# Interleaving the last QK passes with the first attention units, and two reorderings in the linear-attention part

## The diff under test

Only QK passes 8 to 11 stay ahead of the attention. Passes 12 to 15 use banks 4 and 5 in place of 0 to 3 and stand between the scores and maximum passes of units 0 to 2, on TensorE, ScalarE and VectorE alike. The four subtractions that make the low parts of the centred layer-1 weights go from VectorE to GpSimd, two ahead of its first unit and two ahead of its third. The centring of `wsg` comes earlier on VectorE. In layer 1, GpSimd no longer multiplies K with the token scale `bc`; VectorE multiplies V (in PSUM) with it and then sums with K. `ZR(0)` stands ahead of `PHI(12)`.

```diff
--- before.py
+++ after.py
@@ -212,6 +212,10 @@
             else:
                 eng.wait_ge(plo, g + 1 - sum(u < g for u in LO_DVE))
 
+        def qk_bank(p):
+
+            return p if p < 8 else p % 4 if p < 12 else 4 + p % 2
+
         def tr_bank(h):
 
             return 0 if h == 0 else 5
@@ -342,7 +346,7 @@
             group_var(7, gm, 0, CT, g1_var_in, 1, g1_var)
 
             def qk_dst(p):
-                return 2 * (p // 4) + (p // 2) % 2, PS[:, p if p < 8 else p % 4, :]
+                return 2 * (p // 4) + (p // 2) % 2, PS[:, qk_bank(p), :]
 
             def QK(p):
 
@@ -350,7 +354,13 @@
                 if p % 4 == 0:
                     pe.wait_ge(wp_hi, p // 4 + 1)
                     pe.wait_ge(wpr_lo, p // 4)
-                pe.wait_ge(qk_lo, p - 3 if p >= 12 else p - 7)
+                if p < 12:
+                    pe.wait_ge(qk_lo, p - 7)
+                elif p < 14:
+                    pe.wait_ge(v_lo, 8)
+                    pe.wait_ge(ws_ok, CT)
+                else:
+                    pe.wait_ge(qk_lo, p - 1)
                 for c in range(CT):
                     ins = mm3(dst, wqh[:, w, c, :], wql[:, w, c, :], xh[:, c, half(p % 2)], xl[:, c, half(p % 2)], c == 0, c == CT - 1)
                 ins.then_inc(qk_mm, 1)
@@ -422,7 +432,9 @@
                 pe.wait_ge(mx_red, 8 * h + 8)
                 if h == 0:
                     pe.wait_ge(c_in, 16 * 4)
-                elif h > 1:
+                elif h == 1:
+                    pe.wait_ge(qk_lo, 4 * PAIRS)
+                else:
                     pe.wait_ge(y_ok, 2 * h - 2)
                 pe.transpose(PS[0:TT, tr_bank(h), 0:P], mx[:, h % 2, :], ident[:]).then_inc(mt_ps, 1)
 
@@ -451,25 +463,24 @@
 
             pe.wait_ge(f7_in, 2)
             pe.wait_ge(m_row, 1)
-            for p in range(8, 4 * PAIRS):
+            for p in range(8, 12):
                 QK(p)
+                if p == 8:
+
+                    pe.wait_ge(memsets, 4)
+                    pe.wait_ge(sign_ok, 1)
+                    pe.wait_ge(v_lo, 7)
+                    for c in range(CT):
+                        ins = pe.matmul(PS[:, 4, :], cmean[:], wsg[:, c, :], start=c == 0, stop=c == CT - 1)
+                    ins.then_inc(cs_mm, 1)
                 if p == 10:
 
-                    pe.wait_ge(memsets, 4)
                     pe.wait_ge(s_lo, 1)
                     pe.wait_ge(mx_red, MX_AHEAD)
                     for i in range(2):
                         for s in (wsum_h, wsum_l):
                             ins = pe.matmul(PS[:, 6 + i, :], cmean[:], s[:, half(i)], start=s is wsum_h, stop=s is wsum_l)
                     ins.then_inc(cw_mm, 1)
-                if p == 11:
-
-                    pe.wait_ge(memsets, 4)
-                    pe.wait_ge(sign_ok, 1)
-                    pe.wait_ge(v_lo, 8)
-                    for c in range(CT):
-                        ins = pe.matmul(PS[:, 4, :], cmean[:], wsg[:, c, :], start=c == 0, stop=c == CT - 1)
-                    ins.then_inc(cs_mm, 1)
 
             def SC(g):
 
@@ -481,7 +492,7 @@
                 if g == 0:
                     pe.wait_ge(k2_ms, 1)
                 if g < 2:
-                    pe.wait_ge(qk_lo, 4 * PAIRS - 2 + 2 * g)
+                    pe.wait_ge(qk_lo, 10 + 2 * g)
                 if g >= 2:
                     pe.wait_ge(phi, g - 1)
                 for c in range(2):
@@ -498,7 +509,7 @@
                     wait_lo(pe, g)
                     if g == 0:
                         pe.wait_ge(v_lo, 8)
-                        pe.wait_ge(ws_ok, CT)
+                        pe.wait_ge(qk_lo, 4 * PAIRS - 1)
                     if kp == 0 and g >= 8:
                         pe.wait_ge(y_ok, g // 4 - 1)
                     if g % 8 == 4 and g // 8 < H - 1:
@@ -529,14 +540,23 @@
                     ins = pe.transpose(PS[:, bank, q * P:(q + 1) * P], y_tok[:, hf * 4 + q, c * P:(c + 1) * P], ident[:])
                 ins.then_inc(yt_mm, 1)
 
-            for g in range(UNITS + 1):
+            SC(0)
+            QK(12)
+            MX(MX_AHEAD)
+            SC(1)
+            QK(13)
+            MX(MX_AHEAD + 1)
+            QK(14)
+            MX(MX_AHEAD + 2)
+            QK(15)
+            for g in range(2, UNITS + 1):
                 x = g + MX_AHEAD
                 if g < UNITS:
                     SC(g)
 
                 if x % 8 == 0 and x // 8 <= H:
                     TR(x // 8 - 1)
-                if x < UNITS:
+                if g >= 3 and x < UNITS:
                     MX(x)
                 if g >= 3:
                     AV(g - 3, 0)
@@ -675,7 +695,7 @@
                 if n in (4, 5):
                     pe.wait_ge(raw_u, n - 3)
                 elif n in (6, 7):
-                    pe.wait_ge(kv_ok, n - 5)
+                    pe.wait_ge(ka_ok, n - 5)
                 elif n < 12:
                     pe.wait_ge(t1_ev, n - 3)
                     if n == 11:
@@ -790,7 +810,7 @@
                     act.wait_ge(sign_ok, 1)
                 elif p == 12:
                     act.wait_ge(wpr_lo, PAIRS + 1)
-                affine(qk(j, 2 * isk)[:, half(hf)], PS[:, p if p < 8 else p % 4, :],
+                affine(qk(j, 2 * isk)[:, half(hf)], PS[:, qk_bank(p), :],
                        bias=cols16[:, isk * CT + j:isk * CT + j + 1]).then_inc(qk_hi, 1)
 
             w_pair_hi(0)
@@ -853,22 +873,13 @@
                     act.wait_ge(xl_d, 2)
                     x_off(0)
 
-            for p in range(8, 4 * PAIRS):
-                qk_evac(p)
-                if p == 8:
-                    act.wait_ge(s_sum, 3)
-                    affine(wsum_h, wsum).then_inc(s_hi, 1)
-                elif p in (9, 10):
-                    x_off(p - 8)
-                elif p < 15:
-                    c = p - 11
-                    act.wait_ge(wc_ok, c + 1)
-                    affine(w1h[:, c, :], w_1in[:, c, :]).then_inc(w1_hi, 1)
-
-            for g in range(UNITS):
+            def w1_high(c):
+                act.wait_ge(wc_ok, c + 1)
+                affine(w1h[:, c, :], w_1in[:, c, :]).then_inc(w1_hi, 1)
+
+            def EXPS(g):
                 act.wait_ge(s_mm, g + 1)
                 if g == 0:
-                    act.wait_ge(wpr_lo, PAIRS + 3)
                     act.wait_ge(wv_lo, 2)
                     act.wait_ge(s_lo, 1)
                     act.wait_ge(cw_mm, 1)
@@ -876,10 +887,33 @@
                     wait_lo(act, g - 3)
                 nc.scalar.activation(P32[g % 3], pair_bank(g % 2), ACT.Exp, bias=LNPS,
                                      scale=0.125 / (WS * WS)).then_inc(p32, 1)
+                if g == 0:
+                    act.wait_ge(wpr_lo, PAIRS + 3)
                 if g >= 4:
                     act.wait_ge(av_mm, g - 3)
                 nc.scalar.activation(Ph[g % 4], pair_bank(g % 2), ACT.Exp, bias=LNPS,
                                      scale=0.125 / (WS * WS)).then_inc(phi, 1)
+
+            qk_evac(8)
+            act.wait_ge(s_sum, 3)
+            affine(wsum_h, wsum).then_inc(s_hi, 1)
+            qk_evac(9)
+            x_off(1)
+            qk_evac(10)
+            x_off(2)
+            qk_evac(11)
+            w1_high(0)
+            w1_high(1)
+            EXPS(0)
+            qk_evac(12)
+            EXPS(1)
+            qk_evac(13)
+            w1_high(2)
+            w1_high(3)
+            qk_evac(14)
+            qk_evac(15)
+            for g in range(2, UNITS):
+                EXPS(g)
             x_off(CT - 1)
             act.wait_ge(yt_mm, 8)
             affine(yTh[:, CT - 1, half(1)], PS[:, 6, :], bias=cols16[:, 8 + CT - 1:8 + CT]).then_inc(yt_hi, 1)
@@ -1029,11 +1063,20 @@
                     w_lo(dst[:, 2 * i:2 * i + 2, :].rearrange("p c o -> p (c o)"), src[:, i * T:(i + 1) * T],
                          hi[:, 2 * i:2 * i + 2, :].rearrange("p c o -> p (c o)"), wr_hi, 2 * n + i + 1, PAIRS - 1 + 2 * n + i)
 
+            def w1_low(c):
+                pool.wait_ge(w1_hi, c + 1)
+                nc.gpsimd.tensor_tensor(w1l[:, c, :], w_1in[:, c, :], w1h[:, c, :], ALU.subtract).then_inc(w1_lo, 1)
+
+            w1_low(0)
+            w1_low(1)
             for g in range(UNITS):
                 if g in LO_DVE:
                     continue
                 if g == 0:
                     pool.wait_ge(cw_mm, 1)
+                if g == 2:
+                    w1_low(2)
+                    w1_low(3)
                 pool.wait_ge(phi, g + 1)
                 if g >= 4:
                     pool.wait_ge(av_mm, g - 3)
@@ -1051,10 +1094,6 @@
                 residual(c, hf)
             for hf in range(HF):
                 power(aa[:, 4 * hf:4 * hf + 4], va[:, 4 * hf:4 * hf + 4], t_pow_in, hf + 1, t_pow)
-            for i in range(4):
-                pool.wait_ge(kf_ok, i + 1)
-                pool.wait_ge(bc_ok, i // 2 + 1)
-                nc.gpsimd.tensor_tensor(ka[:, i, :], Kf[:, i % 2, half(i // 2)], bc[:, i // 2, :], ALU.mult).then_inc(ka_ok, 1)
```

(53 more changed lines are left out.)

## What the kernel has to compute

```python
# layer 0, per image: x is 1024 tokens x 512 channels
x = group_norm(x)                                  # 32 groups
q, k, v = split(w_qkv @ x + b_qkv)                 # 8 heads of 64
y = softmax(q k^T / 8) @ v
x = x + group_norm(w_out @ y + b_out)
# layer 1, tokens
h = rmsnorm(layernorm(t)) * g
Q = phi(h @ wq.T / 8); K = phi(h @ wk.T / 8); v = h @ wv.T   # 8 Q heads, 4 K/V heads
KV = sum_s(K * v); Ksum = sum_s(K)
t = t + (Q * KV / (Q . Ksum + 1e-6)) @ wo.T        # phi(x) = max(elu(x), -0.99) + 1
z = layernorm(t)
y = z @ (sign(w - mean(w)) * mean(abs(w))) + bias
t = t + round(clip(y, -1, 1) * 7) / 7
```

## Baseline

| what | value |
|---|---|
| time, median of 3 runs | 352.92 us (352.71 to 353.16) |
| profiled execution: time, span of its slowest core | 352.86 us, 351.0 us |
| spans of the 8 cores | 348.6 to 351.0 us |
| TensorE matmul (PE) busy | 319.9 us, 91% |
| VectorE (DVE) busy | 251.2 us, 72% |
| ScalarE (ACT) busy | 219.5 us, 63% |
| GpSimd (POOL) busy | 208.1 us, 59% |
| chain that ended last | PE 68%, DVE 12%, issue 8%, POOL 6% |

### Profiler output for the unedited kernel

How to read it: one execution, slowest core, us unless ns; L and a number is a source line. 1 busy time by engine, 2 the same in 40 slices (tenths; PEclk the granted TensorE clock), 3 DMA queues, 4 the chain that set the end, 5 groups by cost and what they waited for, 6 DMA issues and landing times.

```text
span 351.0 us, 7008 instructions; the slowest of 8 cores (348.6 to 351.0 us)
## 1 busy us (share of the span) xinstructions
PE 319.9 (91%) x2928; PEld 178.5 (51%) x2928; DVE 251.2 (72%) x385; ACT 219.5 (63%) x269; POOL 208.1 (59%) x109
## 2 busy tenths in 40 slices
PE   0189999999799999999999999899899999999992
PEld 0134444444246666666666667654465545455551
DVE  1698667758956666666767659705789976998886
ACT  1190577755669999999999999803665431412273
POOL 2169954992279999999999998600142220203155
PEclk9999999999969999999999999999999999999998
DMA  7999590200003030303040100000000000000014
GB/s 171 294 352 317 117 208 4 63 0 0 2 0 76 18 82 13 92 2 92 2 93 2 32 33 2 2 2 0 2 0 2 0 2 2 0 2 0 2 60 179
DMA packets 8303, 20.34 MB, mean 58 GB/s; under 512 B 1616, under 2 KB 2000, under 8 KB 7632
## 3 DMA queue, kind: packets, MB, share of 16 engines
q1 hardware_dynamic: 8272, 19.90, 20.7%
HBM read 11.49 MB, written 2.10 MB: 39 GB/s over the span
## 4 chain that ended last, share of the span: by engine, by line
PE 68%; DVE 12%; issue 8%; POOL 6%; DMA 2%; ACT 2%; SPq 0%; POOLq 0%; DVEq 0%; ACTq 0%
PE PS L327 9%; PE PS L329 9%; PE PS L328 9%; PE PS L417 7%; PE PS L491 5%; PE PS L490 5%; POOL RP L1040 4%; PE PS L512 3%; PE PS L510 3%; PE PS L514 3%; PE PS L367 3%; DMA xn<-in_xT 2%; PE PS L378 2%; POOL x_lo L1040 1%; DVE R L1445 1%
## 5 line engine op out<-in xcount | busy, mean ns | idle before, releaser
L1164 DVE TENSOR_REDUCE mx<-PS 128x1 f32<-128x1024 f32 x64 | 78.3, 1224 | 39.2 <-PE PS L417 39.2
L1040 POOL TENSOR_TENSOR RP<-RP 128x1024 f16<-128x1024 f32 x29 | 61.5, 2135 | 17.4 <-ACT RP L881 17.4
L490 PE MATMUL PS<-R 128*128 128x512 f16 x128 | 49.5, 387 | 1.9 <-DVE R L1150 1.9
L491 PE MATMUL PS<-R 65*128 65x512 f16 x128 | 49.7, 388 | 0.0
L881 ACT ACTIVATE RP<-PS 128x1024 f16<-128x1024 f32 x48 | 49.0, 1020 | 0.0
L877 ACT ACTIVATE RP<-PS 128x1024 f32<-128x1024 f32 x43 | 44.1, 1026 | 7.3 <-PE PS L491 4.2
L510 PE MATMUL PS<-V,RP 128*128 128x65 f16 x384 | 40.3, 193 | 1.2 <-POOL RP L1040 1.2
L512 PE MATMUL PS<-V,RP 128*128 128x64 f16 x384 | 40.3, 195 | 0.0
L417 PE MATMUL PS<-R 128*128 128x512 f16 x128 | 39.5, 390 | 0.9 <-DVE mx L1164 0.9
L514 PE MATMUL PS<-V,RP 128*128 128x65 f16 x384 | 40.2, 192 | 0.0
L510 PEld LDWEIGHTS PS<-V,RP 128*128 128x128 f16 x384 | 35.7, 96 | 7.4 <-POOL RP L1040 2.0
(11 more groups left out here) (226 smaller groups left out, 829.5 us busy)
## 6 DMA issues: line engine op xcount, KB each, us to landing
R<-R SPq DMA_DIRECT2D x48, 128.0 KB, 2.4
R<-in_w SPq DMA_DIRECT2D x1, 2048.0 KB, 20.8
out<-R SPq DMA_DIRECT2D x8, 256.0 KB, 2.1
xn<-in_xT SPq DMA_DIRECT2D x3, 512.0 KB, 8.2
RP<-in_w_pairs SPq DMA_DIRECT2D x3, 512.0 KB, 12.7
RP<-in_w_v SPq DMA_DIRECT2D x1, 1024.0 KB, 12.3
R<-in_w_ffn SPq DMA_DIRECT2D x1, 1024.0 KB, 16.4
R<-in_w_out SPq DMA_DIRECT2D x1, 1024.0 KB, 18.8
```

The lines of the kernel that those rows point to most:

```text
L490: pe.matmul(dst, K1r[:, s1, kt], Q1r[:, s1, half(hf)], start=True, stop=False)
L491: ins = pe.matmul(dst, K2r[0:D + 1, s2, kt], Q2r[0:D + 1, s2, half(hf)], start=False, stop=True)
L1040: nc.gpsimd.tensor_tensor(Pl[g % 4], P32[g % 3], Ph[g % 4], ALU.subtract).then_inc(plo, 1)
L1164: vec.tensor_reduce(mx[:, h % 2, tt:tt + 1], PS[:, 6:8, :], AX.XY, ALU.max).then_inc(mx_red, 1)
```

## A guess before measuring

The prediction took VectorE's load to hold back the first attention units, and GpSimd's 2.09 us a unit to bound the rest. Gains of 4.6 and 0.7 us sum to 5.3 us, giving 347.6 us, range 345.8 to 350.2 us.

## On the chip

The kernel now needs 1.2% less time.

| | before | after |
|---|---|---|
| time, median | 352.95 us (352.71 to 353.4) | 348.98 us (lowest 348.46) |
| ratio, 95% interval | | 0.9881 [0.9865, 0.9897] |
| profiled execution: time, slowest core's span | 352.86, 351.0 us | 348.8, 346.7 us |
| spans of the 8 cores | 348.6 to 351.0 us | 345.0 to 346.7 us |
| granted clock of TensorE, by core | 0.985 to 0.992 | 0.994 to 0.998 |

The change took 3.97 us off (352.95 less 348.98), 1.2%. One run of 378.2 us, in which one die ran disturbed, is left out of the ratio.

A forecast was written before the change was run, and what follows sets the result against it.

The forecast's parts named there:

- VectorE's load bounds the start of the attention: At 90 to 95 us VectorE's centring, low parts and splits hold back the first units' scores and maxima; TensorE's clock then 0.53.
- The QK passes fill the hole: Before unit 2, QK passes of about 2.6 us each fill TensorE's hole, and four low parts leave VectorE.
- The size, 4.6 us: Start of attention: GpSimd's unit 4 at about 101.1 us in place of 105.68 us, a gain of 4.6 us.
- GpSimd's 8.5 us of new work fit into its idle time: Four subtractions of about 2.13 us, done when unit 2 arrives; GpSimd sat idle 12.86 us before its first unit.
- GpSimd's pace, not TensorE's, sets what is left: In the attention, GpSimd's 2.09 us a unit holds TensorE after the early start, so 4.6 us is counted.
- the forecast's way to a slower kernel: GpSimd's extra 8.5 us land in its saturated stretch and VectorE's additions delay the projections: about 354.5 us; slower 0.05.
- TensorE by itself could gain nearly 6 us: At the start of attention, TensorE's possible gain without GpSimd's limit, nearly 6 us; only 4.6 us counted.
- Layer 1, 0.7 us: Reciprocals ahead of PHI end TensorE's 0.8 us wait, counted 0.7 us; multiplications for K's first half fit VectorE's projection waits.
- The sum: Whole kernel: 4.6 us from the attention's start plus 0.7 us from layer 1, 5.3 us in all.

## Looking back

### Why the forecast of a gain held, and which of its steps did not

The forecast was 347.6 us, in a range of 345.8 to 350.2 us; it took 348.98 us. **The main cause of the gain is that GpSimd begins its saturated run of attention units earlier, because VectorE no longer holds back the first ones.** From GpSimd's unit 4 to its last the attention takes 118.8 us before (118.76) and after (118.79); what changed is when unit 4 starts, counted from the last V eviction (ScalarE takes the last V bank out of PSUM; nothing up to there was changed): at 36.44 to 37.76 us before, at 33.6 us after, on every core. That GpSimd's run sets the end is shown by the changed kernel with two of its weight subtractions moved from GpSimd's idle time ahead of unit 2 to behind unit 2: the same work, unit 4 4.16 us later, the end 4.14 us later, and 352.94 us, the time of the kernel before. TensorE's granted clock fell to 0.68 there behind the delay, and still the 118.8 us from unit 4 on stayed as they were.

- **VectorE's load bounds the start of the attention: right.** The forecast had VectorE's centring, low parts and splits hold back the first scores and maxima. It was busy 5.00 of 5 us, TensorE waited 1.9 us and then 0.7 us for it, and in the next 5 us TensorE's granted clock was 0.53, its 512-column matmuls 0.43 us apart in place of 0.22: the lower of the two levels, 1.2 and 2.4 GHz. After the change neither these waits nor the drop are there; with only the four low parts taken off VectorE the 1.9 us are 0.3 us, and the drop is gone too. The Trainium skill, "TensorE: Matmul & The Clock Gate", Part 1, has the clock go down to half when the array has been too little busy. The trace agrees in that the drop follows the waits; in other runs here a wait of about that length brought none.
- **The QK passes fill the hole: right as it stands, but not the larger part of the gain.** The forecast named them first and the four low parts taken off VectorE second, with one price for both and no share for either. With those four alone moved to GpSimd unit 4 came at 34.25 us, 2.2 to 3.5 us earlier than before; with the QK passes interleaved alone (and the weights centred earlier), at 35.5 to 35.7 us, 0.9 to 2.3 us earlier; with both, at 33.6 us. The two remove the same hold-up, so their gains do not add up: put in second, the interleaving brings 0.65 us and the low parts 1.9 us. With the low parts on GpSimd and the layer-1 part, but all QK passes ahead of the attention, the kernel took 349.59 us against 348.98 us. So the low parts on GpSimd bring most of the gain of this stage, and the interleaving adds 0.6 to 0.7 us to them. With the interleaving alone VectorE still held TensorE back, for 1.5 to 1.7 us.
- **The size, 4.6 us: a little too high.** Unit 4 of GpSimd was put at 101.1 us; it came at 102.31 us on a core that started 0.8 us later, so 0.4 us late (as late as the exponentials of unit 2, at 96.12 us on that core against 94.9) and a gain of 4.2 us. That gain is against the slowest core of before, whose trace the forecast used; the other seven cores began unit 4 at 36.44 to 37.60 us and won 2.8 to 4.0 us.
- **GpSimd's 8.5 us of new work fit into its idle time: right.** They were done 2.63 us before unit 2 came.
- **GpSimd's pace, not TensorE's, sets what is left: right**, by the 118.8 us and by the moved subtractions. GpSimd's new work in its saturated stretch was the forecast's way to a slower kernel; half of that work put there cost 4.1 us. That TensorE by itself could gain nearly 6 us, as the forecast had it, no run shows.
- **Layer 1, 0.7 us: the wait right, the size a little low, one reason wrong.** It is 1.0 us, measured from GpSimd's last unit to the end (126.6 us to 125.6 us, in the whole change and, within 0.1 us, with the layer-1 part alone). TensorE's wait of 0.8 us for the reciprocals ended. The forecast let VectorE's new multiplications fit into its waits for the projections. But those waits did not shrink; they went from 2.1 to 2.9 us. What paid for the four multiplications (0.69 us each, 2.8 us) is that `PHI` and `CLAMP` got faster once GpSimd no longer multiplied beside them: two `PHI` 2.58 us before, 1.47 us after, and 2.9 us less over all of both. That was not foreseen.
- **The sum.** On the cores that the traces are read from, 4.17 and 0.96 give 5.1 us against the forecast's 5.3; that this is so close is in part luck, as one term was 0.4 us too high and the other 0.3 us too low. The timed gain is 3.97 us. Of the difference 0.8 us in the profiled pair is the later start of the slowest core; and only two cores of before had the full 283.1 us that the forecast started from.

A rule for instructions of the two engines that slow each other is in the Trainium skill, "SBUF — State Buffer", section "SBUF: two separate sides": VectorE and GpSimd have a pair of ports in common, which a VectorE operation with two SBUF inputs and a GpSimd operation that reads SBUF hold in turn, each for the whole instruction. The traces agree: with the low part of one more unit moved to VectorE, the two engines' subtractions side by side took 3.01 us (1.21 us alone) and 3.04 us (2.12 us alone), and VectorE's maxima, which read PSUM, did not change (1.21 to 1.23 us).

What stays open is how much of the gain is TensorE's clock and how much the waits. The same code before the change let unit 4 begin anywhere between 35.9 and 37.8 us, and the granted clock fell at slightly different places there. On two of its cores unit 2 began at 32.6 us; where the 512-column matmuls were 0.22 us apart again from 98.9 us, unit 4 began at 36.90 us, and where they were still 0.43 us apart at 100.4 us, at 37.76 us. That fits the clock, but no run held the clock and left the rest. Nor was the earlier centring of the weights timed apart from the interleaving.

### What to carry to other kernels

Find the engine that runs back to back through the long stage, here GpSimd at 2.09 us a unit, though its share of the whole span is the lowest of the four: what is won ahead of its first saturated unit was won at the end here, to the tenth of a microsecond, and work put into its idle time before that point was free, while the same work one unit later cost its full length. Count distances from the last event that a change leaves alone; cores and chips that start differently then agreed within 0.2 us, as long as TensorE's clock did not fall. Of a change with several parts, take each alone before giving the credit to the most visible one.

### What the runs showed of the hardware that was not expected

- Moving one subtraction of 2.1 us from the saturated GpSimd to VectorE, whose queue had room, made the attention longer: both engines' subtractions grew to 3.0 us side by side, and TensorE waited 2.23 to 2.28 us. On the one core whose granted clock stayed at 1.00 it cost 1.0 us; on the seven whose clock fell (0.66 over 5 us on one) 2.4 to 2.7 us.
- A wait of TensorE does not always bring the clock down: with the interleaving alone a wait of 1.5 to 1.7 us left it at 1.00 on all cores, and with the moved subtraction a wait of 2.24 us did so on one core, while nearly the same wait was followed by a fall on the seven others. Before the change it fell on all cores, with waits of 1.9 us and, right behind, 0.3 to 0.7 us. What decides it is not shown.
- Beside one of GpSimd's multiplications a `CLAMP` of VectorE, which has one SBUF input, took 1.00 us; the same one took 0.43 us after the change, when GpSimd no longer multiplied beside it.
- The changed kernel's eight cores agree on the distance from the last V eviction to unit 4 within 0.02 us (33.59 to 33.61); before, where the clock fell, one code spreads over 1.3 us (36.44 to 37.76).
